# Depthwise 5x5 convolution as Toeplitz products: the grouped 1x1 taken out of them, fp32 products replaced by three fp16 ones

## The diff under test

The Toeplitz matrices keep only the depthwise taps, so each is block diagonal: eight 16x16 blocks. GpSimd zeroes both buffers once at the start. For each half type it scales the band by 32 and splits it in an fp16 part and an fp16 rest (split), and SyncE places the eight blocks with eight DMAs (place). The split bands of all six halves lie in w2p, where the second expert weights go later. The qkv weights are scaled by 32 too, and the results are scaled back in later copies. The turned activations go to an fp32 buffer u3; ScalarE copies them to fp16 (x_hi), and GpSimd takes the rest (x_lo). Each fp32 product becomes three fp16 ones. The grouped 1x1 becomes a 128x128 block matrix that replaces the identity in kv1, and for the queries four products (mix) ahead of q1_out, which now reads PSUM. The order of the queues of SyncE, ScalarE and GpSimd changes with it.

```diff
-        xp = [ar_x(XN) for _ in range(TY)]
-        xpv = [a.rearrange("p (b g y) -> p b g y", b=B, g=GG) for a in xp]
+        xp = [ar_x(2 * XN, F16) for _ in range(TY)]
+        xpv = [[a[:, i * XN:(i + 1) * XN].rearrange("p (b g y) -> p b g y", b=B, g=GG) for i in range(2)] for a in xp]
...
-        th = [ar_t(TW) for _ in range(2)]
+        th = [ar_t(2 * TW, F16) for _ in range(2)]
+        thv = [a.rearrange("p (m s k) -> p s k m", s=2, m=P) for a in th]
...
-            sp.wait_ge(s_th[0], 2)
-            sp.wait_ge(s_th[1], 2)
-            sp.dma_start(bandf[0][:], band_d[:, 2 * BW:3 * BW]).then_inc(s_band[0], 16)
-
-            for n in range(WPIECES):
+            def place(h):
+
+                sp.wait_ge(s_bsp, h + 1)
+                if h >= 2:
+                    sp.wait_ge(s_tz, 2 * h - 2)
+                for c in range(CI):
+                    sp.dma_start(th[h % 2][c * WW:(c + 1) * WW, c * 2 * HB:(c + 1) * 2 * HB], band2[h][c * WW:(c + 1) * WW, :]).then_inc(s_th[h], 16)
+
+            def load_piece(n):
+
                 src = w1_d if n < WPIECES // 2 else w2_d
                 at = n % (WPIECES // 2) * WST
                 if n >= 2:
                     sp.wait_ge(s_wl, n - 1)
                 sp.dma_start(wst[n % 2][:], src[:, at:at + WST]).then_inc(s_wst[n % 2], 16)
+
+            sp.wait_ge(s_thz, 2)
+            place(0)
+            place(1)
+            sp.dma_start(bandf[0][:], band_d[:, 2 * BW:3 * BW]).then_inc(s_band[0], 16)
+            for n in range(2):
+                load_piece(n)
+            place(2)
+            place(3)
+            for n in range(2, 4):
+                load_piece(n)
+            place(4)
+            for n in range(4, 6):
+                load_piece(n)
+            place(5)
+            for n in range(6, WPIECES):
+                load_piece(n)
...
+            for a in th:
+                nc.gpsimd.memset(a.bitcast(F32), 0.0).then_inc(s_thz, 1)
...
+            def split(h):
+
+                n, g = h // 2 % 2, h % 2 * HB
+                if h % 2 == 0:
+                    pool.wait_ge(s_band[n], 16 * (h // 4 + 1))
+                band = bandf[n][:, g:g + HB].rearrange("p (k x) -> p k x", x=WW)
+                hi, lo = (band2[h].rearrange("p (x s k) -> p s k x", x=WW, s=2)[:, i] for i in range(2))
+                nc.gpsimd.tensor_scalar(band, band, S, None, ALU.mult).then_inc(s_bhi, 1)
+                pool.wait_ge(s_bhi, 2 * h + 1)
+                nc.gpsimd.tensor_copy(hi, band).then_inc(s_bhi, 1)
+                pool.wait_ge(s_bhi, 2 * h + 2)
+                nc.gpsimd.tensor_tensor(lo, band, hi, ALU.subtract).then_inc(s_bsp, 1)
+
+            def x_lo(n):
+
+                ty, c = n // CH, n % CH
+                pool.wait_ge(s_xh, n + 1)
+                hi, lo = (xpv[ty][i][:, 2 * c:2 * c + 2, :, 2:2 + HH].rearrange("p b g y -> p (b g) y") for i in range(2))
+                nc.gpsimd.tensor_tensor(lo, u3[n % 2].rearrange("p (n y) -> p n y", y=HH), hi, ALU.subtract).then_inc(s_xlo, 1)
...
-            toeplitz(0, 0, GG // 4)
-            toeplitz(0, GG // 4, GG // 2)
-            toeplitz(1)
-            toeplitz(2)
-            for n in range(4):
-                w_lo(n)
-            toeplitz(3)
-            for n in (4, 5):
-                w_lo(n)
-            toeplitz(4)
-            for n in (6, 7):
-                w_lo(n)
-            toeplitz(5)
-            for n in range(8, WPIECES):
+            split(0)
+            split(1)
+            for n in range(CH):
+                x_lo(n)
+            split(2)
+            split(3)
+            for n in range(CH, 2 * CH):
+                x_lo(n)
+            split(4)
+            split(5)
+            for n in range(2 * CH, 3 * CH):
+                x_lo(n)
+            for n in range(WPIECES):
...
+            def x_hi(ty, c):
+
+                n = ty * CH + c
+                act.wait_ge(s_xp, n + 1)
+                if n == 0:
+                    act.wait_ge(s_pads, 2 * TY)
+                copy(xpv[ty][0][:, 2 * c:2 * c + 2, :, 2:2 + HH].rearrange("p b g y -> p (b g) y"),
+                     u3[n % 2].rearrange("p (n y) -> p n y", y=HH)).then_inc(s_xh, 1)
...
             for c in range(CH):
+                x_hi(0, c)
                 qkv_out(1, c)
+            for c in range(CH):
+                x_hi(1, c)
             for c in range(CH):
                 for i in range(2):
                     kv0_out(c // 2, c % 2 * 2 + i)
                 qkv_out(2, c)
+                if c:
+                    x_hi(2, c - 1)
+            x_hi(2, CH - 1)
             for n in range(4):
                 w_hi(n)
 
-            act.wait_ge(s_xp, TY * CH)
+            act.wait_ge(s_xlo, TY * CH)
             nc.scalar.dma_start(xch, x_ch).then_inc(s_xch, 16)
             for n in range(4, 6):
                 w_hi(n)
             kv1_out(0)
-            for n in range(6, 10):
+            for n in range(6, 8):
+                w_hi(n)
+            for h in range(2 * TY):
+                act.wait_ge(s_th[h], 16 * CI)
+            for n in range(8, 10):
                 w_hi(n)
             kv1_out(1)
             for n in range(10, WPIECES):
...
-                if n == 0:
-                    dve.wait_ge(s_pads, 2 * TY + 2)
+                if n >= 2:
+                    dve.wait_ge(s_xlo, n - 1)
                 src = u1[n % 2].rearrange("p (x g e) -> p g e x", x=WW, g=GG)
-                dst = xpv[ty][:, 2 * c:2 * c + 2, :, 2:2 + HH].rearrange("p b g y -> p g b y")
+                dst = u3[n % 2].rearrange("p (b g y) -> p g b y", b=2, g=GG)
                 v.transpose(dst, src).then_inc(s_xp, 1)
 
             def back1(n):
...
-                pe.wait_ge(s_th[h], n % 2 + 1)
+                pe.wait_ge(s_th[h], 16 * CI)
                 if n % 4 == 0:
-                    pe.wait_ge(s_xp, CH * (ty + 1))
+                    pe.wait_ge(s_xlo, CH * (ty + 1))
                 if n >= 2:
                     pe.wait_ge(s_b1, n - 1)
                 for i in range(4):
 
                     for dy in (2, 0, 4, 3, 1):
                         y0, y1 = (max(0, 2 - dy), min(HH, HH + 2 - dy)) if dy != 1 else (0, HH)
-                        at = (g % 8 * KS + dy) * P
-                        ins = mm_(out[:, :, y0:y1], th[h % 2][:, at:at + P], xpv[ty][:, :, g, y0 + dy:y1 + dy], start=dy == 2, stop=dy == 1)
+                        hi, lo = (thv[h % 2][:, i, g % 8 * KS + dy, :] for i in range(2))
+                        xh, xl = (xpv[ty][i][:, :, g, y0 + dy:y1 + dy] for i in range(2))
+                        mm_(out[:, :, y0:y1], hi, xh, start=dy == 2, stop=False)
+                        mm_(out[:, :, y0:y1], hi, xl, start=False, stop=False)
+                        ins = mm_(out[:, :, y0:y1], lo, xh, start=False, stop=dy == 1)
...
-                        ins = nc.tensor.transpose(ps[4 + n % 2][:, i * P:(i + 1) * P], dwf[:, a:a + P], ident)
+                        ins = mm_(ps[4 + n % 2][:, i * P:(i + 1) * P], dwf[:, a:a + P], pwt[:, ty * C:(ty + 1) * C], start=True, stop=True)
...
+            def mix(c):
+
+                pe.wait_ge(s_b2, 2 * CH + c + 1)
+                if c == 0:
+                    pe.wait_ge(s_kv1, 2 * CH)
+                elif c >= 2:
+                    pe.wait_ge(s_q1, c - 1)
+                mm_(ps[4 + c % 2], pwt[:, 2 * C:3 * C], dwf[:, c * CN:(c + 1) * CN], start=True, stop=True).then_inc(s_pt, 1)
+
             back_to_channels(0, (0,))
+            mix(0)
+            mix(1)
             numerators1(0)
+            mix(2)
             numerators1(1)
+            mix(3)
             back_to_channels(0, (1,))
...
```

More of the change, by code:

```diff
@@ L61 @@
 S = 32.0
+HB = GG // 2 * KS * WW
 UN = 1.0 / (S * S)
@@ L137, in build @@
         wq = sb("wq", TY * C)
-        pwt = sb("pwt", TY * GG * CI)
-        pwv = pwt[:].rearrange("p (k o) -> p k o", o=CI)
+        pwt = sb("pwt", TY * C)
         wproj = sb("wproj", 2 * C)
@@ L146, in build @@
         w2p = sb("w2p", E * FB * 2 * C, F16)
+        band2 = [w2p[:, h * 2 * HB:(h + 1) * 2 * HB] for h in range(2 * TY)]
         w2v = w2p[:].rearrange("p (k s h) -> p k s h", s=2, h=C)
@@ L188, in build @@
         u1 = [ar_u(CN) for _ in range(2)]
+        u3 = [ar_u(CN) for _ in range(2)]
         ar_u.again()
@@ L260, in build @@
         s_fw, s_xp = sem("qkv_turned"), sem("x_on_partitions")
-        s_th = [sem(f"toeplitz{h}_built") for h in range(2 * TY)]
+        s_wqs, s_thz, s_bhi, s_bsp = sem("wq_scaled"), sem("toeplitz_zero"), sem("band_hi"), sem("band_split")
+        s_xh, s_xlo, s_pt = sem("x_hi"), sem("x_lo"), sem("q1_mixed")
+        s_th = [sem(f"toeplitz{h}_placed") for h in range(2 * TY)]
         s_tz, s_b1, s_b2 = sem("dw_done"), sem("dw_back1"), sem("dw_back2")
@@ L306, in sum_ranks @@
             return engine.tensor_tensor(yb[0][:, a], yb[0][:, a], yb[1][:, a], ALU.add)
[L308 to L317, removed]
         block = ctx.enter_context(nc.Block())
@@ L402, in _ @@
         def _(pool):
-            for a in xpv:
```

(43 more changed lines are left out.)

## What the kernel has to compute

```python
qkv = conv(layernorm_over_channels(x), w_qkv)         # 1x1, 128 -> 384
agg = conv(conv(qkv, w_dw, groups=384),               # depthwise 5x5
           w_pw, groups=48)                           # grouped 1x1, 8 channels each
qkv = concatenate([qkv, agg], axis=1)                 # two scales, 8 heads each
q, k = relu(q), relu(k)                               # v gets a column of ones
out = (v k^T) q;  out = out[:-1] / out[-1]
x = x + batchnorm(conv(out, w_proj))                  # 1x1, 256 -> 128
# second layer, on the tokens t of x:
t = t + sum over top 2 experts of gate * (gelu(layernorm(t) w1 + b1) w2 + b2)
```

## Where the time went without the edit

| | us |
|---|---|
| median of 3 runs | 269.6 (267.08 to 269.98) |
| the profiled execution, its own time | 268.52 |
| its span in the trace | 266.5 |
| busy: TensorE (PE) | 192.6 (72%) |
| busy: VectorE (DVE) | 166.8 (63%) |
| busy: GpSimd (POOL) | 162.7 (61%) |
| busy: ScalarE (ACT) | 128.0 (48%) |

### Profiler output for the unedited kernel

The page is one execution under the profiler, slowest core; times in us unless marked ns, Lnnn a source line. Parts: engine busy times, 40 slices in busy tenths (PEclk is TensorE's granted clock), DMA queues, the critical chain, the costliest instruction groups (busy, mean ns, idle before and its releaser), DMA issues.

```text
span 266.5 us, 5723 instructions
## 1 busy us (share of the span) xinstructions
PE 192.6 (72%) x1860; PEld 168.7 (63%) x1860; DVE 166.8 (63%) x540; ACT 128.0 (48%) x254; POOL 162.7 (61%) x198
## 2 busy tenths in 40 slices
PE   0399999999989895697742000399999989996051
PEld 0345969998989794665422000399899989995020
DVE  3879774461384745489888930148878878888042
ACT  2463084324303555538887100277778767883000
POOL 3069999599999554003777776106676656666240
PEclk9999999999999999599795555579999999999655
DMA  5900031350120225000111262347558575641393
GB/s 168 352 13 0 2 107 73 89 230 22 58 64 17 79 81 150 0 2 10 50 59 53 80 195 75 84 158 265 189 185 260 200 258 176 234 151 42 107 274 110
DMA packets 25533, 31.46 MB, mean 118 GB/s; under 512 B 3585, under 2 KB 16153, under 8 KB 25377
## 3 DMA queue, kind: packets, MB, share of 16 engines
q1 hardware_dynamic: 20832, 24.31, 28.0%
q0 software_dynamic: 2272, 4.69, 5.4%
q10 hardware_dynamic: 2400, 2.10, 2.7%
HBM read 14.13 MB, written 6.73 MB: 78 GB/s over the span
## 4 chain that ended last, share of the span: by engine, by line
POOL 32%; PE 22%; DMA 17%; DVE 10%; issue 7%; SPq 6%; ACT 3%; ACTq 1%; POOLq 0%
POOL ar_t L316 21%; PE ps L1002 11%; POOL expert_rows L454 5%; DMA wst<-in_w 4%; PE ps L1243 4%; DMA ar_t<-expert_rows 4%; DMA bandf<-in_band 3%; DMA ar_qf<-rank_rows 3%; POOL w1p L429 3%; PE ps L1102 2%; POOL w2p L429 2%; PE ps L1212 2%; SPq L387 2%; PE ps L1242 2%; SPq L385 2%
## 5 line engine op out<-in xcount | busy, mean ns | idle before, releaser
L316 POOL TENSOR_TENSOR ar_t<-bandf,pwt 128x640 f32<-128x640 f32 (+1 forms) x56 | 60.4, 1116 | 12.5 <-DVE ar_ln L707 12.5
L1049 PEld LDWEIGHTS ps<-ar_x,ar_t 128*128 128x128 f32 x480 | 54.4, 190 | 2.9 <-POOL ar_t L316 1.6
L1049 PE MATMUL ps<-ar_x,ar_t 128*128 128x128 f32 (+2 forms) x480 | 55.3, 274 | 1.2 <-POOL ar_t L316 1.2
L465 POOL DMA_INDIRECT rank_rows<-ar_t x39 | 37.6, 965 | 30.1 <-DVE ar_t L975 29.4
L454 POOL DMA_INDIRECT expert_rows<-ar_t,rt x32 | 32.1, 1004 | 26.5 <-ACT ar_t L602 18.0
L1002 PE MATMUL ps<-ar_ln 128*128 128x128 f16 x468 | 41.3, 226 | 0.0
L1002 PEld LDWEIGHTS ps<-ar_ln 128*128 128x128 f16 x468 | 36.1, 102 | 0.5
L955 DVE SCALAR_TENSOR_TENSOR ar_t<-ar_t 128x512 f16<-128x512 f32 x39 | 27.2, 698 | 13.6 <-ACT ar_t L490 11.9
L1002 PE MATMUL ps<-csh,bs 128*128 x156 | 35.2, 226 | 0.0
L1243 PE MATMUL ps<-w2p,ar_t 128*128 x156 | 34.2, 273 | 1.4 <-DVE ar_t L975 1.4
L1212 PE MATMUL ps<-cst,ar_t 128*128 128x128 f32 x39 | 11.8, 304 | 28.2 <-DMA ar_t<-expert_rows 28.2
(11 more groups left out here) (142 smaller groups left out, 376.3 us busy)
## 6 DMA issues: line engine op xcount, KB each, us to landing
ar_ln<-w1p SPq DMA_DIRECT2D x39, 256.0 KB
wst<-in_w SPq DMA_DIRECT2D x16, 256.0 KB, 2.9
ar_t<-expert_rows SPq DMA_DIRECT2D x39, 65.0 KB, 2.6
bandf<-in_band SPq DMA_DIRECT2D x3, 640.0 KB, 8.4
ar_ln<-in_x_tok SPq DMA_DIRECT2D x4, 256.0 KB, 4.2
ar_u<-in_x_ch ACTq DMA_DIRECT2D x1, 1024.0 KB, 4.8
ar_qf<-rank_rows SPq DMA_DIRECT2D x4, 256.0 KB, 5.5
ar_qf<-rank_rows ACTq DMA_DIRECT2D x4, 256.0 KB, 6.5
```

Source lines behind the costliest of these rows:

```text
L316: ins = engine.tensor_tensor(out[:, o, g0:g1], band, w.unsqueeze(2).unsqueeze(3).broadcast_to(shape), ALU.mult)
L465: pool.indirect_dma_start(back_d, bass.IndirectOffsetOnAxis(ap=meta[u][:, 1:2].bitcast(U32), axis=0), yy[u], None).then_inc(s_ysc[u], 16)
L1049: ins = mm_(out[:, :, y0:y1], th[h % 2][:, at:at + P], xpv[ty][:, :, g, y0 + dy:y1 + dy], start=dy == 2, stop=dy == 1)
```

## Forecast, written ahead of the run

GpSimd's 60.4 us of building matrices was taken to bound the kernel before, with TensorE nearly as full. Against query copies at 107.7 us, -10, -8, +5, +8 and +13 gave +8 us: 278 us, range 266 to 288.

## Timing with the edit

Run time went up by 19.1%.

The changed kernel takes 321.5 us (median of 4 runs, 318.6 to 322.2), the kernel before 269.3 us: the ratio is 1.191, with a 95% interval of 1.181 to 1.201. The change makes the kernel 52 us slower. Forecast were 278 us.

A forecast was written before the change was run, and what follows sets the result against it.

The forecast's parts named there:

- -8 us of stalls: In the convolution, GpSimd's building of matrices goes, and its stalls with it: 8 us less before the query copies.
- 32 were forecast: GpSimd's new work in the convolution: six splits at 3 us each and twelve x_lo at 1.16 us, 32 us in all.
- A split of 3 us: GpSimd's splitting of the filter bands into fp16 parts: six splits, estimated at 3 us each.
- Sixteen fp16 products in 0.89 us, so a step of 60 in 3.3 us and -10 us for twelve: Convolution on TensorE: fp16 steps priced from the experts' products at 3.3 us each, saving 10 us.
- 50 us for the fp32 steps: Convolution on TensorE before: a step of 40 records takes 4.2 us, twelve take 50.
- The dense matrices of the grouped 1x1, +5: Dense matrices in kv1 and mix give back 4 to 6 us of TensorE's saving; 5 in the sum.
- A late first step, +4: Convolution's start: turned chunks go through two u3 buffers and x_lo stands behind two splits; first step about 4 us later.
- held-up key copies, +4: The second type's chunks hold up the key copies another 4 us.
- Two waits behind place (the DMAs that place the matrices), 8 and 5 us: TensorE waits for kv1_out(0) after step 5, 8 us, and for kv1_out(1) behind pieces 6 to 9, about 5 us.
- The terms given for the first, 3.6, 3.2 and 2.5 us: Parts of TensorE's wait after step 5: place 3.6 us, a load 3.2, scaling and splitting 2.5; given as 8 us.
- The rest unchanged: Everything outside the summed terms was taken as unchanged, giving about 278 us.

## Review

### Why the prediction was right on the direction and wrong on the size

Forecast were 278 us (266 to 288), measured 321.5. The largest single cause of the 52 us: GpSimd's splits of the filter bands write and read their fp16 parts by steps of 160 bytes and take 7.8 us each, 46.8 us in all, ahead of everything that TensorE waits for up to 79 us. With those writes made contiguous alone, the kernel takes 302.3 us instead of 321.5. (That kernel and the others with a contiguous layout leave the matrices with other elements, so they give the price of the accesses and are no repair.) The other causes are fp16 products that read their weights by the same step, two waits of TensorE behind the placing of the matrices, and the granted clock that falls after the waits.

- **GpSimd leads the stage before, and the build goes: -8 us of stalls.** The 60.4 us of building went, but 60.0 us came in (46.8 of splits, 13.2 of rests), where 32 were forecast. And there were no 8 us of stalls to win: between the first and the last product of the convolution TensorE was idle for 2.6 us in the kernel before, 1.2 of them for the matrices, although the build stood on the chain. The forecast gave no row for this term.
- **A split of 3 us.** This is the step that failed first, as the late start hangs on it. The estimate had no row for a cast or a subtraction with a stride. Scaling took 1.86 us, the cast 2.94, the subtraction 2.99; contiguous they take 1.83, 0.72 and 1.41, so even the best layout gives 4.0. The Trainium skill ("GPSIMD Engine Reference", 7. Performance pitfalls for Q7 kernels) says that reading by byte steps over 8 costs about half as much again an element. Here the cast only writes by steps, and it went to 4.1 times (0.72 to 2.94 us).
- **Sixteen fp16 products in 0.89 us, so a step of 60 in 3.3 us and -10 us for twelve.** Wrong in sign: a step took 4.85 us at the full clock of 2.4 GHz, and the twelve were busy for 60.3 us where the fp32 ones were for 55.3, so 5 us more. The price was taken from products whose weights lie side by side; here they lie 160 bytes apart. With the weights read contiguously a step took 3.5 us, nearly as forecast, and the kernel 315.7 us, which is not clear of the noise; with the splits contiguous too it saved 9.7 us (302.3 to 292.6 us). The forecast's 50 us for the fp32 steps was too low as well: 38 records in 4 us include those already under way, and a step took 4.6 us, not 4.2. The Trainium skill ("Advanced Engine Details and Errata", SBUF Cachelines) says that accesses which each go to another 16-byte line pay a penalty: the trace agrees, 81 ns a product against 58.
- **The dense matrices of the grouped 1x1, +5.** Near: kv1 took 9.5 us where the transpositions took 4.3, of which some 1.5 are a lower clock; the four products mix took about 1 us each and stand mostly behind the first query copy.
- **A late first step, +4, and held-up key copies, +4.** The mechanism was right, the size was not: the first step came 15.6 us late (39.4 against 23.8 us), and TensorE waited another 7.8 us in the key copies, 23.4 us for 8. With contiguous splits the first step came at 32.6 us and that wait shrank to 1.4. With the fp16 rests of the second type put ahead of the next two splits the wait in the key copies went and the kernel took 314.7 us, though a later wait grew from 9.5 to 16.8 us. About 3 of the 15.6 us arose before the first split, in VectorE (see the last part).
- **Two waits behind place (the DMAs that place the matrices), 8 and 5 us.** Right in sum: 9.5 and 3.6 us. The terms given for the first, 3.6, 3.2 and 2.5 us, add up to 9.3 and not to 8; an issue took 0.6 us and not 0.43 (eight in 4.9 to 5.4 us). With the copies put ahead of the pieces the kernel took 313.7 us. The sum treated the two as lost time to be added, but part of it was hidden: once the waits went, 9.7 us of waiting appeared at numerators1, behind the last expert pieces.
- **The rest unchanged.** What follows the start of the query copies cost 1.6 us more in the traces, so nearly right. Left out were two things ahead of it. The granted clock, 1.00 throughout the convolution before, is 0.88 on average after, and the work of TensorE that did not change there took about 4 us longer. And the forecast never said that the last ten pieces, queued behind place(5), are a limit of their own. With contiguous splits, contiguous weights and the copies ahead of the pieces together the kernel took 285.3 us, and TensorE was idle for 12.4 us before numerators1.

The account, the edits taken in this order: 321.5 us less 19.3 for contiguous splits, less 9.7 for contiguous weights, less 7.3 for the order of the copies gives 285.3 us. Of the remaining 17 us against before, 14 stand ahead of the query copies, where ScalarE was still at the last pieces while the convolution had been turned back 10.6 us earlier (110.9 against 121.5 us). How much of them is the place of the pieces in SyncE's queue, and how much the splits of 4.0 us, the first step at 32.6 instead of 23.8 us and the dense matrices that come before, was not separated.

### What to carry to other kernels

Price an operation only by a row with the same access pattern: the stride alone made a cast 4.1 times and a matmul 1.4 times as long. A count of records in a window includes those already under way at its edge; a whole stretch divided by its steps does not. That an engine leads the chain does not say how much is won without it: here the next engine was idle for 2.6 us. A layout that makes one DMA contiguous is paid for by whoever writes and reads around it; whether a layout exists here that is correct and cheap for all three was not tried. When work moves between in-order queues, follow every queue to its last item: a wait taken away in the middle came back in part behind the ten loads at the end.

### What the runs showed of the hardware that was not expected

Beside GpSimd's zeroing some operations of VectorE were slow, on other data. GpSimd zeroes the two matrix buffers from 0.7 to 9.4 us and then the pads and two small tiles up to 12.9 us (start us, us, ...):

```profile
0.72 8.66 POOL L421 MEMSET ar_t<- 128x5120 f32 x2 [0.29 <-POOLq L1385]
9.32 0.57 POOL L424 MEMSET ar_x<- 128x512 f16 x1
```

In the kernel before its zeroings ended at 3.1 us. The four normalising operations and a tiny one of 8 columns, in VectorE's timeline of the changed kernel (start us, us, ...):

```profile
8.17 1.24 DVE L722 TENSOR_SCALAR sm<-mv 128x8 f32<-128x8 f32 x1
...
10.62 2.95 DVE L757 TENSOR_SCALAR ar_ln<-ar_ln,mv,sm 128x128 f32<-128x128 f32 x4
```

The same in the kernel before:

```profile
8.10 0.17 DVE L672 TENSOR_SCALAR sm<-mv 128x8 f32<-128x8 f32 x1
...
9.48 1.11 DVE L707 TENSOR_SCALAR ar_ln<-ar_ln,mv,sm 128x128 f32<-128x128 f32 x4
```

The tiny one ended at 9.41 us, as the zeroing of the matrix buffers did (9.38), and the four ran beside that of the pads. The same four on the second half of the data, from 17.35 us on and with GpSimd idle, took 1.11 us as before. Not everything was slowed: the batch statistics beside the large zeroing took 1.64 us for eight, as before, and operations of 8 columns between 9.93 and 10.7 us 0.17 us each, as before. The two slow groups cost 2.9 us, and everything after them starts 3 us later: GpSimd's own first split was released at 18.55 us where the first build began at 15.55. The Trainium skill ("GPSIMD Engine Reference", 8. Key points) says that GpSimd shares its SBUF interfaces with VectorE and that VectorE instructions contend for them when they run in a 2-port performance mode or have two SBUF inputs. The rows agree that some are held up and others not; the slow ones here have one tensor as input, and no row shows in which mode they ran. No run left the zeroing out.

A wait of TensorE cost more than its length here. After the 9.5 us idle ahead of L1119 (the matmuls of kv1) the granted clock of the changed kernel was near its 1.2 GHz level for some 3 us: sixteen records took 3.50 us, where the sixteen just before the wait had taken 2.00. The window of the trace (us, length, busy, granted clock, DMA share, GB/s):

```profile
106.00:109.00 3.00, 3.00 (x16) 0.53 0.00 0
109.00:114.00 5.00, 5.00 (x64) 1.00 0.00 0
```
